# A two-layer transformer block on one core: attention in a written-out order with its own PSUM banks, token-major rows, earlier first weights

### Which function is being tuned?

```
x = x + layernorm(gla_layer(layernorm(x)))
h = layernorm(x)
q, k, v = rmsnorm(h) @ (q_w, k_w, v_w)            # 16 heads of 128
p = softmax(where(causal, q @ k.T * 192**-0.5, -1e9))
hid = h + (p @ v) @ o_w
x2 = rmsnorm(hid)
top_w, top_i = top_k(softmax(x2 @ gate_w.T), 4)
x = x + layernorm(hid + routed(x2, top_w, top_i) + shared(x2))
```

### What does the change do?

The three first loads of attention weights (v, q, k of lap 0) go into a fixed place while the first layer runs, and GpSimd splits them between its own steps. The attention's loop is replaced by eight laps written out. A table of times gives the order of the steps on each engine over all laps, and a table gives each step its PSUM bank; a step waits for the last reader of what was in its bank before. The output projection has tokens on the partitions, two blocks of 128 tokens x 256 channels to a bank, with the attention's result as the stationary operand: 96 matmuls of 256 columns in a lap, in place of 48 of 512. y is token-major throughout, so the transposes of y (32 of 128x128 in the first layer, 32 in the experts) and their copies are left out. The diagonal matrix in the experts' start moves to another tile. Of the order tables one is shown.

```diff
--- before.py
+++ after.py
...
+                    sp.wait_ge(s_aw, u)
+                    sp.dma_start(keep["aw_in"][:], dram["aw_" + "vqk"[u]][:, 0]).then_inc(s_aw_in, 16)
...
+            def split(k):
+                pool.wait_ge(s_aw_in, 16 * (k + 1))
+                hi, lo = keep["aw_hi"]["vqk"[k]], keep["aw_lo"]["vqk"[k]]
+                nc.gpsimd.tensor_copy(hi[:], keep["aw_in"][:]).then_inc(s_aw_hi, 1)
+                pool.wait_ge(s_aw_hi, k + 1)
+                nc.gpsimd.tensor_tensor(lo[:], keep["aw_in"][:], hi[:].bitcast(F32), ALU.subtract).then_inc(s_aw, 1)
...
+                if n == "xn" and u >= 5:
+                    split(u - 5)
...
-                assert n == "nyT"
-                after(pe, (u, "yt1", "yt0"), *emptied("NY", u))
-                return turn("NY", yt)
...
+                if n in ("yt0", "yt1"):
+                    t = 2 * u + int(n[2])
+                    after(act, (u, "nxnb"))
+                    return nc.scalar.activation(keep["y"][:, t, :], x[u][:, t - 2 * u], ACT.Identity, bias=col(NEXT + NB_S, t),
...
-                return copy(keep["y"][:, :, u * W:u * W + W], halves(bank("NY")))
...
-        S = [psum[:, 0:2, :].rearrange("p a n -> p (a n)"), psum[:, 2:4, :].rearrange("p a n -> p (a n)")]
-        T = [psum[:, 4, :], psum[:, 5, :]]
-        O = psum[:, 6, :]
-        J = psum[:, 7, :]
...
+        SCORE_AT = ((67.41, 67.73, 71.75, 87.3, 77.58, 88.66, 91.11, 112.42), (89.7, 123.49, 112.55, 127.09, 127.22, 131.34,
+            131.83, 140.15), (128.41, 146.77, 147.41, 151.15, 151.34, 155.72, 156.29, 159.4), (165.94, 165.09, 167.96, 178.05,
+            178.46, 179.05, 180.35, 184.67))
...
+        SCORE_BANK = ((6, 4, 2, 2, 3, 3, 0, 3), (2, 3, 6, 0, 5, 0, 4, 1), (4, 2, 3, 3, 1, 0, 3, 0), (7, 5, 6, 2, 5, 3, 6, 3))
...
+        PV_BANK = ((2, 7), (7, 5), (4, 1), (5, 6))
+        OPROJ_BANK = ((0, 6, 2, 1), (3, 5, 2, 6))
+        LAP = 127.53
...
+        def done_earlier(n, lap):
+            return lap == 0 and n[0] in ("whi", "wlo") and n[1] != "o"
+
+        ORDER = {e: [n for _, n in sorted((AT[n] + LAP * lap, (n, lap)) for n in AT for lap in range(LAPS)
+                                          if ENGINE[n[0]] == e and not done_earlier(n, lap))] for e in KINDS}
...
+        COUNT = {(n, lap): k + 1 for e in ORDER for k, (n, lap) in enumerate(ORDER[e])}
...
+        TURNS = {k: sorted((AT[n] + LAP * lap, n, lap) for n in BANK if k in banks(n) for lap in range(LAPS)) for k in range(8)}
+        PLACE = {(k, n, lap): i for k in TURNS for i, (_, n, lap) in enumerate(TURNS[k])}
+        LAST_READER = {"qk": "qklo", "v": "vlo", "score": "exp", "turn": "turnlo", "pv": "olo", "oproj": "add"}
+
+        def after(eng, *needs):
+            for e in STEPS:
+                counts = [COUNT[n, lap] for lap, *names in needs for n in names if (n, lap) in COUNT and ENGINE[n[0]] == e]
+                if counts:
+                    eng.wait_ge(STEPS[e], max(counts))
+
+        def emptied(n, lap):
+            for k in banks(n):
+                i = PLACE[k, n, lap]
+                if i:
+                    _, m, earlier = TURNS[k][i - 1]
+                    yield earlier, (LAST_READER[m[0]], *m[1:])
+
+        def bank(n, a=0, z=512):
...
-        def everywhere(eng, s, plan, steps, work):
-            run(eng, s, plan, steps, -1, "before", work)
-            run(eng, s, plan, steps, 0, "first", work)
-            with eng.Fori(1, HP - 1) as i:
-                run(eng, s, plan, steps, i, "middle", work)
-            run(eng, s, plan, steps, HP - 1, "last", work)
-            run(eng, s, plan, steps, HP, "after", work)
...
-                for h in range(2):
-                    last = product3(nc, J, (w_hi["o"][:, h, m * P:m * P + P], w_lo["o"][:, h, m * P:m * P + P]),
-                                    (o_hi[h][:, g, :], o_lo[h][:, g, :]), h == 0, h == 1)
...
+                assert kind == "oproj"
+                _, b, j = n
+                g = j // 2
+                after(pe, (lap, ("olo", 2 * b, g), ("olo", 2 * b + 1, g), ("wlo", "o")), *emptied(n, lap))
+                for i in range(2):
+                    at = (2 * j + i) % 4 * P
+                    for h in range(2):
+                        last = product3(nc, bank(n, i * D, i * D + D), (o_hi[h][:, g, at:at + P], o_lo[h][:, g, at:at + P]),
+                                        (w_hi["o"][:, h, :], w_lo["o"][:, h, :]), h == 0, h == 1)
...
+            for n, lap in ORDER["pe"]:
+                work(n, lap).then_inc(pe_s, 1)
...
+                if kind == "whi":
+                    k = n[1]
+                    act.wait_ge(s_win, 16 * (1 + 4 * lap + {"o": 0, "v": -3, "q": -2, "k": -1}[k]))
+                    after(act, (lap - 1, *USERS[k]))
+                    return copy(w_hi[k][:], w_in[:])
...
+                rows = y[:, 4 * j + 2 * b:4 * j + 2 * b + 2, :]
+                return nc.vector.tensor_tensor(rows, rows, bank(("oproj", b, j)).rearrange("p (i n) -> p i n", i=2), ALU.add)
...
+        ones, diag, wrow = tb("r_ones", [P, P]), x2f_all[:, 1, 0, :], tb("r_wrow", [P, D])
...
-            def turn_y(u):
-                if u >= 4:
-                    pe.wait_ge(S["y_base"], u - 3)
-                for i in range(2):
-                    for c in range(DC):
-                        last = nc.tensor.transpose(bank(u % 4, i * D + c * P, i * D + c * P + P),
-                                                   y[:, c, (2 * u + i) * P:(2 * u + i) * P + P], ident[:])
-                last.then_inc(S["turned_y"], 1)
...
-            turn_y(0)
...
-            for step in range(1, UN + 3):
+            for step in range(UN + 1):
                 if step < UN:
-                    turn_y(step)
-                if 0 <= step - 2 < UN:
-                    turn_x2(step - 2)
-                if 0 <= step - 3 < UN:
-                    logits(step - 3)
+                    turn_x2(step)
+                if step:
+                    logits(step - 1)
 
...
-            def base(u):
-                dve.wait_ge(S["turned_y"], u + 1)
-                nc.vector.tensor_copy(ybase(2 * u, 2), bank(u % 4).rearrange("p (i c n) -> p i c n", i=2, c=DC))\
-                    .then_inc(S["y_base"], 1)
...
-        keep = {"y": sb("y", [P, DC, NB * BT])}
+        keep = {"y": sb("y", [P, 2 * NCH, D])}
...
```

More of the change, by code:

```diff
@@ L36 @@
 QHD = 192
[L39 to L62, removed]
+AW_AT = 210912
 def product3(nc, out, w, x, first, last):
@@ L158, in gla_layer @@
                  **{f"A{g}": "A" for g in range(4)}, "O0": "o", "O1": "o", "OS": "osum", "W": "wo", "H2": "h2T", "DN": "dn0", "NX": "nxT",
-                 "NY": "nyT", **{f"GU{j}": f"gu{j}" for j in range(6)}}
+                 **{f"GU{j}": f"gu{j}" for j in range(6)}}
         EMPTIED = {"XI": ("inbn", "xcp", "inh0", "inh1"), "HT": ("hlo",), "QK": ("qe", "ke"), "Z": ("zmin",), "G": ("sg",),
@@ L791, in asem @@
             return sem("attn_" + name)
[L793 to L799, removed]
+        w_in, w_hi, w_lo = keep["aw_in"], keep["aw_hi"], keep["aw_lo"]
+        qk_hi = [tb(f"a_qkhi{k}", [P, 2, 1024], F32R) for k in range(2)]
+        qk_lo = [tb(f"a_qklo{k}", [P, 2, 1024], F32R) for k in range(2)]
         v_hi = [tb(f"a_vhi{b}", [P, 8, 256], F32R) for b in range(2)]
@@ new lines, in attention_layer, with parts @@
+        ident, y = keep["ident"], keep["y"]
+        xx = (keep["xx_hi"], keep["xx_lo"])
+        pe_s, act_s, dve_s, pool_s = (asem(n + "_steps") for n in ("tensor", "scalar", "vector", "gpsimd"))
+        s_win = asem("weights_loaded")
+        def parts(t):
+            return 1 + t // 4
+        QK_AT = ((46.81, 48.32, 46.8, 59.11), (82.87, 74.24, 87.59, 115.17), (117.26, 127.14, 130.76, 123.99), (150.38,
+            147.84, 145.25, 156.64))
+        V_AT = ((46.36, 91.35, 72.55, 64.59), (127.3, 137.74, 136.79, 136.91))
@@ new lines, in attention_layer, with place @@
+        AT, BANK, ENGINE = {}, {}, {}
+        def place(table, kind, values):
+            for i, a in enumerate(values):
+                if kind in ("whi", "wlo"):
+                    table[kind, "qkvo"[i]] = a
+                    continue
+                for j, b in enumerate(a):
+                    if kind in ("turn", "turnhi", "turnlo"):
+                        for k, c in enumerate(b):
+                            table[kind, i, j, k] = c
+                    else:
+                        table[kind, i, j] = b
@@ new lines, in attention_layer, with banks @@
+        COUNT = {(n, lap): k + 1 for e in ORDER for k, (n, lap) in enumerate(ORDER[e])}
+        STEPS = {"pe": pe_s, "act": act_s, "dve": dve_s, "pool": pool_s}
+        def banks(n):
+            return range(BANK[n], BANK[n] + 1 + (n[0] == "score" and n[2] >= 4))
+        TURNS = {k: sorted((AT[n] + LAP * lap, n, lap) for n in BANK if k in banks(n) for lap in range(LAPS)) for k in range(8)}
+        PLACE = {(k, n, lap): i for k in TURNS for i, (_, n, lap) in enumerate(TURNS[k])}
```

(273 more changed lines are left out.)

301 lines of the change are left out of this document (102 added, 199 removed), and 15 rows, old and new, of tables (SCALAR_AT, TENSOR_AT, TURNHI_AT, TURNLO_AT).

### What does the profiler show before the change?

The page is one execution under the profiler, slowest core; times in us unless marked ns, Lnnn a source line. Parts: engine busy times, 40 slices in busy tenths (PEclk is TensorE's granted clock), DMA queues, the critical chain, the costliest instruction groups (busy, mean ns, idle before and its releaser), DMA issues. The chain is left out here.

```text
span 1594.6 us, 29988 instructions
## 1 busy us (share of the span) xinstructions
PE 1485.8 (93%) x9725; PEld 1266.7 (79%) x9725; DVE 1020.2 (64%) x2388; ACT 856.4 (54%) x2007; POOL 517.8 (32%) x525
## 2 busy tenths in 40 slices
PE   5999996899999999999999999999996986999988
PEld 4899984788888888888888888888874865777757
DVE  5577763677777776776786786777774676222225
ACT  5688874555555555564564555555542401455434
POOL 2112110332332232232332332332332102777760
PEclk8999997999999999999999999999997698999998
DMA  3000001000000000000000000000000642333336
GB/s 115 2 29 15 15 15 34 7 9 13 8 15 8 7 14 7 7 20 1 7 20 1 7 20 1 7 20 1 1 1 30 174 97 86 98 105 102 104 116 231
DMA packets 47796, 62.48 MB, mean 39 GB/s; under 512 B 13360, under 2 KB 34560, under 8 KB 47552
## 3 DMA queue, kind: packets, MB, share of 16 engines
q1 hardware_dynamic: 40096, 40.36, 8.3%
q0 software_dynamic: 7584, 20.72, 4.2%
HBM read 44.41 MB, written 16.65 MB: 38 GB/s over the span
## 5 line engine op out<-in xcount | busy, mean ns | idle before, releaser
L1245 POOL TENSOR_TENSOR a_prob<-a_prob,a_inv 128x256 f32<-128x256 f32 (+6 forms) x224 | 284.5, 1284 | 495.8 <-DVE a_inv L1225 486.9
L1172 ACT ACTIVATE a_pthi<-psum 128x512 fp32r<-128x512 f32 (+3 forms) x384 | 174.3, 490 | 81.5 <-PE psum L1096 75.4
L1221 DVE TENSOR_TENSOR a_ptlo<-psum,a_pthi 128x512 fp32r<-128x512 f32 (+3 forms) x384 | 197.3, 548 | 30.2 <-ACT a_pthi L1172 27.3
L1165 ACT ACTIVATE a_prob<-psum,a_nmx 128x256 f32<-128x256 f32 (+6 forms) x224 | 177.7, 793 | 50.4 <-PE psum L1096 18.2
L1214 DVE TENSOR_REDUCE a_nmx<-psum 128x1 f32<-128x128 f32 (+7 forms) x256 | 194.0, 758 | 8.7
L1096 PE MATMUL psum<-ident,a_prob 128*128 128x128 f32 x1120 | 161.5, 275 | 8.1 <-DVE a_ptlo L1221 5.6
L1096 PEld LDWEIGHTS psum<-ident,a_prob 128*128 128x128 f32 x1120 | 132.6, 141 | 28.6 <-issue 6.7
L67 PE MATMUL psum<-a_qkhi 128*128 128x512 f32 (+4 forms) x384 | 140.2, 365 | 1.9 <-ACT a_probfirst L1165 0.7
L1149 ACT ACTIVATE a_qkhi<-psum 128x512 fp32r<-128x512 f32 x128 | 76.6, 598 | 114.8 <-PE psum L69 110.7
L67 PE MATMUL psum<-a_pthi,a_vhi 128*128 128x512 f32 (+3 forms) x384 | 133.2, 347 | 1.9 <-DVEq L983 1.4
L69 PE MATMUL psum<-a_pthi,a_vlo 128*128 128x512 f32 (+3 forms) x384 | 133.7, 348 | 0.0
(11 more groups left out here) (335 smaller groups left out, 3953.7 us busy)
## 6 DMA issues: line engine op xcount, KB each, us to landing
e_wr<-picked_rows SPq DMA_DIRECT2D x16, 512.0 KB, 10.5
e_wr<-in_moe_w SPq DMA_DIRECT2D x8, 512.0 KB, 5.7
g_xf<-in_xT SPq DMA_DIRECT2D x8, 256.0 KB, 3.5
x<-g_x SPq DMA_DIRECT2D x8, 256.0 KB, 2.0
aw_in<-in_aw_v SPq DMA_DIRECT2D x8, 256.0 KB, 2.7
aw_in<-in_aw_o SPq DMA_DIRECT2D x8, 256.0 KB, 2.7
x_rows<-e_x2t SPq DMA_DIRECT2D x8, 256.0 KB, 2.1
e_wr<-in_moe_w SPq DMA_DIRECT2D x2, 1024.0 KB, 9.0
```

Of the source, the lines that this page charges most:

```text
L1165: return nc.scalar.activation(probs(s)[:, 0:keys], scores(s), ACT.Exp, bias=nmx[:, s % 8:s % 8 + 1], accum_out=tot[:, s % 8:s % 8 + 1])
L1172: return nc.scalar.activation(to, of, ACT.Copy)
L1221: return nc.vector.tensor_tensor(to, of, hi.bitcast(F32), ALU.subtract)
L1245: return nc.gpsimd.tensor_tensor(x, x, by, ALU.mult)
```

### How fast was the old version?

| | us |
|---|---|
| median of 3 runs (1595.65 to 1598.66) | 1598.48 |
| the profiled execution's own time | 1596.47 |
| its span in the profile | 1594.6 |
| TensorE (PE) busy | 1485.8 (93%) |
| VectorE busy | 1020.2 (64%) |
| ScalarE busy | 856.4 (54%) |
| GpSimd (POOL) busy | 517.8 (32%) |

### Did it help?

The changed kernel takes 1533.03 us (median of 4 runs, 1531.79 to 1534.23) against 1598.26 us before.

A forecast was written before the change was run, and what follows sets the result against it. TensorE was taken to bound the kernel where the change acts. Savings of 5.5 + 3 + 6 + 2 + 5.5 less 1 gave 21 us, so 1577.5 us, with a range of 1560 to 1592 us.

The forecast's parts named there:

- 6 for the laps: Attention's eight laps: a better order wins 6 us, a third of the some 18 us thought possible.
- 2 for the drain: End of the last lap: output projections sharing one bank wait 0.78 us three times; separate banks give 2 us.
- narrower output projections: Attention's output projections: twice as many matmuls, of 256 columns, estimated to cost 1 us in all.
- The step that failed: Inside the attention: TensorE's busy time limits what order can win to 2.1 to 2.3 us per 100, some 18 us.
- the first wait: Attention's start: TensorE waits 6.23 us for first weights to be loaded and split; about 5.5 us go.
- The way to a slower kernel: Attention's laps and drain: order runs further ahead, laps win nothing, fill and drain lose 25 us; about 1608 us; slower 0.05.
- The start and the turns in the first layer: Before and at the attention's start: early weights save about 5.5 us, dropping eight turns of y saves 3 us.
- The turns of y in the experts: Experts' start: eight turns at about 1.06 us each, two hidden behind the 5.24 us wait; about 5.5 us go.

### Why the direction was right and the size wrong

The change took 65 us off 1598 (ratio 0.9597, 0.9582 to 0.9611) where 21 us were forecast. The main cause is that a projection no longer waits for the bank of the projection before it: in the old order that alone is worth 34.9 us (1592.7 to 1557.8). The second is the new order with its own banks, some 21 us. Both lie in the attention, which fell from 962.1 to 911.8 us. There the forecast had counted 7 us net: 6 for the laps, 2 for the drain, less 1 for the narrower output projections.

- **The step that failed: "inside the attention TensorE is busy for 97.7 to 97.9 us of each 100, so a better order can win back at most 2.1 to 2.3 us per 100, some 18 us over eight laps", of which a third was counted.** Busy time was taken as a bound, and it is none. A lap fell from 117.1 to 112.9 us, 3.6%, while busy time rose by 2.1 to 2.3 us per 100. The profile draws a matmul of 256 columns 0.28 us long where the next can start 0.11 us later, so a wait up to the difference between them shows no idle time at all. The waits stood under the weight load: 31.4 us from 400 to 1100 us, 29.1 of them behind the remainders of projections in bank 7, and none after the change. The idle time that did show was mostly another: once a lap, where the hardware loop turns, TensorE waited 1.4 to 1.7 us. With the laps written out but order and banks put back, busy time rose from 97.9 to 99.1 us of 100 and a lap was 0.4 us shorter; with the banks then free it rose by 0.8 us more and a lap was 2.5 us shorter.
- **The cause, by taking parts back.** With the old order and the old banks put back, and all else changed, the kernel took 1592.7 us. With the old order but all banks free it took 1554.4 us, and with only the projections' banks free 1557.8 us. So 34.9 us of these 38.3 hang on the single bank of the projections. Some 5 us of that the kernel before had already saved, since it dealt the first lap's projections to two banks: its attention took 962.1 us, against 967.6 us with the old order and banks put back. The new order, with the banks found for it, gives the last 21 us (1554.4 to 1533.0). How much of those 21 us its own banks give apart from the order was not separated.
- **Written-out laps in place of the hardware loop are not the cause.** With order and banks put back, a written-out lap took 116.8 us against 117.1 in the loop. That lap also has the narrower output projections, which cost some 0.2 us of it by the estimate below, so some 0.6 us of the 4.2 a lap are the loop's.
- **Fill and drain were left almost out of the sum.** The drain was given 2 us (three waits of 0.78 us) and the fill nothing beyond the first wait. What the attention takes over eight steady laps fell from 25.2 to 8.3 us. TensorE was busy for 49.9 us of its first 50 in place of 43.7, and for 47.0 us of its last 50 in place of 39.3. With order and banks put back this overhang was 33.6 us (967.6 - 934.0), and with the banks then free 18.4 us (932.5 - 914.1), so the banks, and the new order with its own, each have a part in it.
- **The way to a slower kernel, a drain that waits longer because the order runs further ahead, did not come.** The last 50 us became denser, as above. Its price of 1608 us still counted the drain's 2 us as won; without them it is some 1610.
- **The start and the turns in the first layer: 5.5 + 3 us forecast, 8.3 us measured** at the attention's first matmul, 4.8 for the weights and 3.5 for the rest. At the end the early weights are worth 3.1 us, not 5.5: with the weights late again the first matmul came 4.8 us later, but the attention took 1.8 us less, some 1.2 of them because it spent 2.9 us instead of 5.4 at the low clock, and 1536.1 us stood against 1533.0.
- **The turns of y in the experts: 5.5 us forecast, 4.8 us measured** from the attention's last matmul to the end. The forecast let two of eight turns hide and priced each at 1.06 us, which would be 6.4 us for six; the next matmul starts 0.85 us after such a turn (1238.19 to 1239.04 us), which would be 5.1.
- **The narrower output projections: 1 us of loss forecast.** No run isolates it. From the starts in the traces (0.118 us apart for 256 columns, 0.231 for 512) it is 96 x 0.118 - 48 x 0.231 = 0.2 us a lap, some 2 us in all, an estimate.

### What carries over to other kernels?

A TensorE that is busy for 98% of a stretch can still lose 4% to waits: compare the starts of its matmuls with the closest spacing of their shape, and read the waits of the weight loads too. The idle time that does show may be another matter: here most of it was the turn of the loop, and without the loop a lap of 117 us was 0.4 us shorter. Where results leave PSUM in two steps on two engines, a single bank for many short products makes each wait for both copies; banks that another role leaves empty for a while can take them, even with the order as it is. Price the fill and the drain of a pipeline apart from its steady laps, since the same waits stand uncovered there.

### What did the runs show of the hardware?

In all six kernels the granted clock stood at 0.50, the 1.2 GHz level, when the attention's matmuls began, and rose to 1.00 after 2.9 to 5.8 us of the attention. Matmuls of 512 columns start 0.43 us apart at 0.50 (258.17 and 258.60 us in the changed kernel) and 0.23 us apart at 1.00. How long the low clock lasted did not follow the wait before:

| kernel | TensorE before the start | at 0.50 |
|---|---|---|
| changed | 7.80 us idle, four transposes, 2.12 us idle | 5.4 us |
| order and banks put back | 7.80, four, 2.11 | 3.2 us |
| old order, all banks free | 7.80, four, 2.11 | 3.4 us |
| old order, only the projections moved | 7.80, four, 2.12 | 4.8 us |
| first weights late again | 7.81, four, 6.63 | 2.9 us |
| before | 1.42, four, 6.23 | 5.8 us |

The windows in which it rose, for the second, third, fourth and last row:

```profile
258.00:260.00 2.00, 0.61 (x3) 0.52 (x4) 0.69 (x1) 0.60 (x1) 0.00 (x0) 0.94 0.00 0
258.00:260.00 2.00, 2.00 (x8) 1.63 (x7) 0.69 (x1) 0.60 (x1) 0.00 (x0) 0.73 0.01 3
260.00:262.00 2.00, 2.00 (x8) 1.57 (x7) 0.69 (x1) 0.29 (x1) 0.00 (x0) 0.60 0.00 0
268.00:270.00 2.00, 1.85 (x9) 1.06 (x7) 0.03 (x1) 0.60 (x1) 0.00 (x0) 0.71 0.00 0
```

At half speed the 2.9 us between the shortest and the longest are worth some 1.4 us, an estimate, so an earlier start can be worth a microsecond more or less by where the clock happens to rise: here 4.8 us earlier gained 3.1 us. These are single profiled executions, one of each kernel.
